# The last tile of a cross-attention and the first of the causal attention laid into each other

**Trace summary.** How to read it: one execution, slowest core, us unless ns; L and a number is a source line. 1 busy time by engine, 2 the same in 40 slices (tenths; PEclk the granted TensorE clock), 3 DMA queues, 4 the chain that set the end, 5 groups by cost and what they waited for, 6 DMA issues and landing times.

```text
span 1364.9 us, 30121 instructions
## 1 busy us (share of the span) xinstructions
PE 1231.6 (90%) x12488; PEld 827.3 (61%) x12488; DVE 809.4 (59%) x1801; ACT 659.7 (48%) x1110; POOL 155.2 (11%) x180
## 2 busy tenths in 40 slices
PE   5996997999999999999999999999986998429997
PEld 2674775555656666666666666666664565416664
DVE  2443885565467677767777677677764687511111
ACT  2331332333266666666666666666663554202222
POOL 0000000000010100101010010101002221042222
PEclk9997997999999999999999999999998998659999
DMA  8677000100190000000000000000002664022221
GB/s 301 267 293 225 1 1 1 48 0 0 49 261 26 26 26 2 26 26 26 26 25 13 15 25 26 26 26 2 1 2 71 205 205 155 31 82 37 43 42 13
DMA packets 47039, 91.36 MB, mean 67 GB/s; under 512 B 7490, under 2 KB 38594, under 8 KB 43588
## 3 DMA queue, kind: packets, MB, share of 16 engines
q1 hardware_dynamic: 41572, 84.63, 18.8%
q0 software_dynamic: 4080, 4.22, 1.9%
q10 hardware_dynamic: 1264, 0.72, 0.2%
HBM read 70.19 MB, written 20.28 MB: 66 GB/s over the span
## 4 chain that ended last, share of the span: by engine, by line
PE 63%; issue 24%; DVE 6%; ACT 3%; DMA 2%; POOL 1%; SPq 1%; POOLq 0%; DVEq 0%; ACTq 0%
PE psA L1824 10%; PE psS L1811 8%; PE psC L1838 7%; PE psD L1772 6%; PE psD L1779 6%; PE psS L2096 6%; PE psB L1824 4%; PE psB L1766 2%; PE psC L2114 1%; PE psB L2114 1%; PE psB L1532 1%; ACT arena L809 1%; PE psD L1532 1%; POOL moe_slots L626 1%; SPq L378 1%
## 5 line engine op out<-in xcount | busy, mean ns | idle before, releaser
L1217 DVE TENSOR_SCALAR_CACHE_REDUCE arena<-psS 128x1604 f32<-128x1604 f32 x128 | 234.1, 1829 | 160.4 <-PE psS L1811 160.3
L802 ACT ACTIVATE arena<-arena,least 128x1604 f32<-128x1604 f32 x128 | 209.0, 1633 | 29.2 <-DVE arena L1217 29.2
L1824 PEld LDWEIGHTS psA<-ident,arena 128*128 128x128 f32 x1024 | 114.6, 141 | 98.2 <-issue 68.6
L1824 PE MATMUL psA<-ident,arena 128*128 128x128 f32 x1024 | 162.7, 281 | 6.6 <-ACT arena L809 5.8
L809 ACT ACTIVATE arena<-psA 128x512 f32<-128x512 f32 x128 | 76.5, 597 | 108.4 <-PE psA L1824 108.4
L1811 PE MATMUL psS<-relbuf,region 32*128 32x400 f32 (+1 forms) x1024 | 122.2, 546 | 0.6 <-ACT relbuf L790 0.6
L1838 PE MATMUL psC<-arena 128*32 128x128 f32 (+1 forms) x3328 | 115.5, 275 | 1.0 <-DVE cT L1241 1.0
L1824 PE MATMUL psB<-ident,arena 128*128 128x128 f32 (+1 forms) x640 | 112.7, 274 | 0.0
L1772 PE MATMUL psD<-region,x_wk 128*32 128x401 f32 x984 | 105.5, 500 | 0.8 <-DVE arena L1211 0.7
L796 ACT ACTIVATE relbuf<-psD,x_k 128x401 f32<-128x401 f32 x120 | 71.5, 596 | 66.9 <-PE psD L1772 66.9
L1779 PE MATMUL psD<-x_wv,region 128*128 128x256 f32 (+1 forms) x390 | 101.5, 380 | 0.0
(11 more groups left out here) (359 smaller groups left out, 1938.9 us busy)
## 6 DMA issues: line engine op xcount, KB each, us to landing
arena<-in_ctx SPq DMA_DIRECT2D x8, 1664.0 KB, 6.9
arena<-in_ctxT SPq DMA_DIRECT2D x8, 1601.0 KB, 10.2
arena<-in_L_ffn_w SPq DMA_DIRECT2D x8, 1536.0 KB, 6.6
region<-in_ctxT SPq DMA_DIRECT2D x16, 600.0 KB, 4.2
moe_slots<-region SPq DMA_DIRECT2D x1, 9159.0 KB, 34.8
rel_scratch<-relbuf SPq DMA_DIRECT2D x18, 256.0 KB, 2.0
relbuf<-rel_scratch SPq DMA_DIRECT2D x64, 64.0 KB, 2.0
region<-in_ctxT SPq DMA_DIRECT2D x16, 200.5 KB, 2.5
```

Of the source, the lines that this page charges most:

```text
L802: act.activation(p4[p % 2], p4[p % 2], ACT.Exp, bias=least4[:, p % 2:p % 2 + 1], scale=-1.0, accum_out=total4[:, j, p:p + 1]).then_inc(sem ...
L1217: ts(p4[p % 2].rearrange("p (r k) -> p r k", r=QTR), psS[:, :].rearrange("p (r k) -> p r k", r=QTR)[:, :, 0:WQ], -1.0, None, ALU.mult, ALU ...
L1824: ins = pe.transpose((psA, psB)[g % 2][0:KEYS4[k], i_ * P:(i_ + 1) * P], p4[p % 2][:, k * P:k * P + KEYS4[k]], ident[:])
```

**Starting point.**

| what | value |
|---|---|
| time, median of 3 runs | 1374.12 us (1371.23 to 1377.18) |
| the profiled execution, its own time | 1366.71 us |
| its span in the trace | 1364.9 us |
| TensorE matmul (PE) busy | 1231.6 us, 90% of the span |
| VectorE (DVE) busy | 809.4 us, 59% |
| ScalarE (ACT) busy | 659.7 us, 48% |
| GpSimd (POOL) busy | 155.2 us, 11% |
| mean granted TensorE clock | 0.959 |
| last weighted values of the cross-attention | 107.95 to 111.01 us |
| normalisation of the first causal tile | 114.35 to 116.27 us |

**Reference program.**

```python
# x: (16, 64, 256), ctx_512: (16, 1601, 128)
x = x + _L0_xattn_ref(_layernorm(x, axis=-1), ctx_512, ctx_512, Wq, bq, Wk, bk, Wv, bv)
x = x + _L0_attn_ref(_layernorm(x, axis=-1), ...)      # 16 heads, causal, rotary, one null key
...
# _L0_xattn_ref: one head
q, k, v = query @ Wq + bq, key @ Wk + bk, value @ Wv + bv
out = softmax(q @ k.T) @ v
# _L0_attn_ref: scores of 8 plain and 8 rotated columns per head
scores = where(mask, (qs @ ks.T) * sem_scale + (qg @ kg.T) * geo_scale, -1e9)
out = (softmax(scores) @ v).reshape(b, t, H * v_hd) @ wo
```

**Change tried.** GpSimd takes the root of the first causal tile's variance right behind those of the cross-attention, and clears the value blocks once the last scores are made. VectorE normalises causal tile 0 inside cross-attention tile 6. TensorE turns it ahead of the last weighted values, projects it right behind them, and only then turns the last cross-attention rows (into psD in place of psB) and multiplies them by the value weights, after the causal values of tile 0. VectorE normalises causal tile 1 ahead of the queries and keys of tile 0, and adds the last cross-attention tile to x behind them. ScalarE's copies of the identity and the mask come ahead of the last tile. The new function `weighted` holds the matmuls that stood in TensorE's `tile`.

```diff
--- before.py
+++ after.py
@@ -531,7 +531,8 @@
             with pool.Fori(0, TILES) as t:
                 root(t + N1)
 
-            pool.wait_ge(sem("x1_done"), TILES)
+            root(N2)
+            pool.wait_ge(sem("x1_scores"), TILES)
             pool.wait_ge(sem("ld_const"), 7 * 16)
             clear_values(work2, 0)
 
@@ -541,7 +542,7 @@
                     ins = blockdiag(w["kbd"][:, 0, c], w["kT"][:, c, 0])
                 ins.then_inc(sem(pre + "_kbdG"), 1)
 
-            with pool.Fori(0, TILES) as t:
+            with pool.Fori(1, TILES) as t:
                 root(t + N2)
             with pool.Fori(0, TILES) as t:
                 root(t + N3)
@@ -708,8 +709,13 @@
             with act.Fori(0, TILES // 2 - 1) as i:
                 for s in range(2):
                     tile(i, s, 2)
-            for s in range(2):
-                tile(TILES // 2 - 1, s, 1 - s)
+            tile(TILES // 2 - 1, 0, 1)
+            act.wait_ge(sem("ld_const"), 7 * 16)
+            act.activation(ident_r[:], ident[:], ACT.Copy)
+            act.activation(causal_r[:], causal[:], ACT.Copy).then_inc(sem("a2_mask"), 1)
+            copy_norm(N2, twice=True, ps=psD[:, D:2 * D])
+            act.wait_ge(sem("x1_oT_ps"), TILES)
+            act.activation(oT[:, 0, :], psD[:, 0:P], ACT.Copy).then_inc(sem("x1_oT"), 1)
 
 
             def attn_turned(w, pre, t, banks):
@@ -745,11 +751,7 @@
                 if t + 2 < TILES:
                     copy_norm(t + (N2 + 2), twice=True, ps=psD[:, D:2 * D])
 
-            act.wait_ge(sem("ld_const"), 7 * 16)
-            act.activation(ident_r[:], ident[:], ACT.Copy)
-            act.activation(causal_r[:], causal[:], ACT.Copy).then_inc(sem("a2_mask"), 1)
             act.wait_ge(sem("g_set"), 2)
-            copy_norm(N2, twice=True, ps=psD[:, D:2 * D])
             values(0, first=True)
             copy_norm(N2 + 1, twice=True, ps=psD[:, D:2 * D])
             for t in range(TILES):
@@ -997,6 +999,8 @@
                 ch.restart()
                 dve.wait_ge(sem("x1_o"), t + 1)
                 ts(onat[:, 0:P], psC[:, 0:P], rsum[:, s:s + 1], None, ALU.mult).then_inc(sem("x1_on"), 1)
+                if left == 1:
+                    norm(0, N2)
                 if left > 0:
                     turned(t + 1, 1)
                 dve.wait_ge(sem("x1_y"), t + 1)
@@ -1016,9 +1020,10 @@
             with dve.Fori(0, TILES // 2 - 1) as i:
                 for s in range(2):
                     tile(i, s, 2)
-            for s in range(2):
-                tile(TILES // 2 - 1, s, 1 - s)
-            dve.wait_ge(sem("x1_done"), TILES)
+            tile(TILES // 2 - 1, 0, 1)
+            ch(dve.reciprocal(rsum[:, 1:2], sums[:, 1:2]))
+            dve.wait_ge(sem("x1_o"), TILES)
+            ts(onat[:, 0:P], psC[:, 0:P], rsum[:, 1:2], None, ALU.mult).then_inc(sem("x1_on"), 1)
 
 
             def key_blocks(w, pre, both=False):
@@ -1087,10 +1092,11 @@
                 tt(onat[:].rearrange("p (h d) -> p h d", d=DH), vnx[:].rearrange("p (h d) -> p h d", d=DH),
                    bc(rsum[:, 0:H], 2, DH), ALU.mult).then_inc(sem("a2_on"), 1)
 
-            norm(0, N2)
-            queries_keys(0)
             dve.wait_ge(sem("xnT_ps"), N2 + 1)
             norm(1, N2 + 1)
+            queries_keys(0)
+            dve.wait_ge(sem("x1_y"), TILES)
+            tt(xt(TILES - 1), xt(TILES - 1), psC[:, D:2 * D], ALU.add).then_inc(sem("x1_done"), 1)
             for t in range(TILES):
                 tile(t)
             result(TILES - 1)
@@ -1574,12 +1580,8 @@
                                            ident[:])
                     ins.then_inc(sem("x1_pT"), 1)
 
-            def tile(i, s, left):
+            def weighted(i, s):
                 t = i * 2 + s
-                if left > 0:
-                    scores(*after(i, s, 1), t + 2 if left > 1 else None)
-                if left > 1:
-                    queries(t + 2)
                 pe.wait_ge(sem("x1_ptA"), t * 2 + 2)
                 pe.wait_ge(sem("x1_ptB"), t * 2 + 2)
                 pe.wait_ge(sem(f"ld_values1_{s}"), i * 16 + 16)
@@ -1588,6 +1590,14 @@
                         r = slice(j * LQ, (j + 1) * LQ)
                         ins = mm(psC[r, 0:DC], pt1[0:KEYS[k], k, r], c1[s][0:KEYS[k], j, k, :], start=k == 0, stop=k == KT - 1)
                 ins.then_inc(sem("x1_o"), 1)
+
+            def tile(i, s, left):
+                t = i * 2 + s
+                if left > 0:
+                    scores(*after(i, s, 1), t + 2 if left > 1 else None)
+                if left > 1:
+                    queries(t + 2)
+                weighted(i, s)
                 if left > 1:
                     width(t + 2)
                 pe.wait_ge(sem("x1_on"), t + 1)
@@ -1613,8 +1623,10 @@
             with pe.Fori(0, TILES // 2 - 1) as i:
                 for s in range(2):
                     tile(i, s, 2)
-            for s in range(2):
-                tile(TILES // 2 - 1, s, 1 - s)
+            tile(TILES // 2 - 1, 0, 1)
+            turn_norm(N2, psD[:, D:2 * D])
+            weighted(TILES // 2 - 1, 1)
+
 
 
             def values_of(ps, wv, k):
@@ -1701,13 +1713,17 @@
                     content(t + 1)
 
             pe.wait_ge(sem("ld_w2"), 8 * 16)
-            turn_norm(N2, psD[:, D:2 * D])
             projected(0)
+            pe.wait_ge(sem("x1_on"), TILES)
+            pe.transpose(psD[:, 0:P], onat[:, 0:P], ident[:]).then_inc(sem("x1_oT_ps"), 1)
             values_of(psS[:, 0:512], a2_wv, 0).then_inc(sem("a2_v"), 1)
+            pe.wait_ge(sem("x1_oT"), TILES)
+            mm(psC[:, D:2 * D], oT[:, 0, :], x1_wv, start=True, stop=True).then_inc(sem("x1_y"), 1)
             turn_norm(N2 + 1, psD[:, D:2 * D])
             pe.wait_ge(sem("a2_mask"), 1)
             mask(0)
             content(0)
+            pe.wait_ge(sem("x1_done"), TILES)
             for t in range(TILES):
                 tile(t)
             attn_turned_out("a2", TILES - 1, psD)
```

**Outcome.** Faster: a run takes 0.78% less time than it did.

The changed kernel takes 1361.09 us (median of 11 runs, 1354.87 to 1366.79) against 1371.31 us for the kernel before in the same comparison (11 runs, 1369.00 to 1377.18). The ratio is 0.9922 with a 95% interval of 0.9903 to 0.9941, so 10.7 us less (8.1 to 13.3).

A forecast was written before the change was run, and what follows sets the result against it. The prediction took one chain of small dependent steps, not any engine's work, to bound the kernel around the change. The sum was 1374.1 less 13.9 = 1360.2 us, taken as 1360.5, range 1356 to 1366.

The forecast's parts named there:

- The early normalisation fits into an idle gap: End of cross-attention: VectorE's first causal normalisation fills its 1.92 us wait before the copy at 106.30, which hardly moves.
- The projections follow at once, at full clock: TensorE's causal projections start right after the last value product, near 111.1 us, and take 4.0 us, to 115.1.
- The second normalisation hides beside the projections: VectorE normalises causal tile 1 while TensorE projects, then does queries, keys and blocks in 5.25 us, to 120.4.
- The last addition to x: One VectorE step adding the last cross-attention tile to x, claimed to hide under the scores of causal tile 0.
- The scores of tile 0 at full clock, 1.8 us, ending at 122.2: Score product of causal tile 0 on TensorE: estimated 1.8 us, ending at 122.2 instead of 136.13, 13.9 us less.
- Everything later only shifts: All work behind the scores of causal tile 0 was claimed only to shift, keeping the 13.9 us gain.
- Late code or weights starve TensorE: Rival: late instructions or weights stall TensorE's unbroken run and the clock falls again; time 1374 us; within 0.5% given 0.05.

**Why the prediction was right, and where its sum was off.**

The forecast was 1360.5 us, from 1374.1 less 13.9. The kernel takes 1361.09 us. The direction and the range held, and so did the main mechanism: TensorE's work of the causal attention follows the cross-attention without the long waits. That the time came within 0.6 us of the forecast is luck, as two errors cancelled. The kernel before came out at 1371.31 us in the larger comparison, 2.8 us below the 1374.1 that the sum started from. And the measured gain is 10.7 us (8.1 to 13.3), 3.2 us less than the 13.9 of the sum.

**The main cause.** The kernel is faster because TensorE no longer waits for the chain from the last cross-attention tile to the first causal one. That chain was the output row, addition to x, variance, root, normalised rows, turn and copies: the projections started at 118.16 us and now start at 111.03, right behind the last weighted values. Two more waits went with it: the second causal normalisation no longer stands between the keys and the scores of tile 0, and the last cross-attention rows no longer stand ahead of the projections. In what follows, "the distance" is the time from the start of the last weighted values of the cross-attention to the null-key scores of causal tile 2. It was 52.49 us and is 41.77. With the clock held at full speed (mask matmuls that change nothing, written into the idle gaps) the old order needs 47.98 us and the new one 38.51. The order is thus worth 9.5 us. The old order lost 4.5 us by the clock and the new one still loses 3.3, so the clock gives 1.2 us more. These parts add up to the 10.7 us saved in the trace by construction; that the measured times give 10.7 as well is an independent check of the total. Each part is read from one execution. Read on to the first turn of the next stage, 10.6 of the 10.7 us are the order and next to nothing the clock (the old order lost 4.5 and the new one 4.4). So the order carries the gain by either reading, and only the small net share of the clock is uncertain.

**The early normalisation fits into an idle gap: right.** VectorE's copy moved from 106.30 to 106.49 us, and as much as 0.17 us of that was there before the normalisation began; the last weighted values started at 108.03 instead of 107.95. With this move alone, the other two undone, the distance fell by 7.7 us and the kernel took 1364.03 us (ratio 0.9964, 0.9947 to 0.9981, so 2.6 to 7.3 us less).

**The projections follow at once, at full clock: right.** They took 3.8 us (111.03 to 114.86), where 4.0 us and an end at 115.1 were forecast. With the last rows turned and multiplied ahead of them instead, they started at 112.86 and the distance grew by 1.8 us; the measured time of that kernel, 1359.04 us in 5 runs, does not tell it from the changed one.

**The second normalisation hides beside the projections: right.** It ran from 112.11 to 114.03 us, and the key blocks ended at 120.16, where 120.4 was forecast. Put back behind the keys, it made the distance 3.7 us longer (1364.07 us, ratio 0.9953, 0.9932 to 0.9973). The last addition to x, forecast to hide under the scores, ran from 120.07 to 120.48 us beside their start at 120.30. The gains of the moves depend on each other. With the last rows ahead of the projections the second normalisation's move was worth only 1.3 us, and with the second normalisation late the last rows' move cost 0.7 us instead of gaining 1.8.

**The scores of tile 0 at full clock, 1.8 us, ending at 122.2: this term was wrong.** They took 2.93 us, from 120.30 to 123.23: 1.0 us of the forecast gain is missing here. The null-key columns behind them took 1.02 us in place of 0.61. TensorE had idled 2.5 us ahead of the scores, waiting for VectorE's key blocks. The sum priced this idle gap as if it cost nothing, though the granted clock behind the gap of 3.6 us in the kernel before was known to be low (0.66 over 113 to 123 us).

**Everything later only shifts: wrong.** The projections of tile 1, at full clock before the change, fell into the low stretch and took 3.76 us in place of 2.03. The scores of tile 0 end 12.5 us earlier than before (124.18 against 136.67), but those of tile 1 start their null-key columns only 10.6 earlier (137.61 against 148.25). The score product lost 1.0 us, the null-key columns 0.4 and the projections 1.9; together they make the 3.3 that were missing. Filling the gap shows that it was the cause. The clock fell in all four traces with the early normalisation where TensorE idled 2.5 to 5.4 us here, and in neither of the two where masks filled the gap. With three more masks ahead of the scores of tile 0 the product, the null-key columns and the first half of the projections took 1.94, 0.61 and 2.03 us; the clock then fell in the next tile behind a gap of 1.4 us and half the loss came back. With that gap filled too, the clock stayed at 1.00 and the distance was 14.0 us shorter than in the kernel before, the sum as forecast. That kernel took 1356.45 us in 4 runs (ratio 0.9894, 0.9860 to 0.9928); the times alone do not tell it from the changed kernel (0.9922, 0.9903 to 0.9941), so the 3.3 us are shown by the traces.

The granted clock over 121 to 128 us of the changed kernel was 0.51, so TensorE spent nearly those 7 us at 1.2 GHz. The Trainium skill (TensorE: Matmul & The Clock Gate, section "HAM oscillation — how this bites in real kernels") charges such a stretch with its length times (1 - 1.2/2.4). By that the loss is an estimate of 3.5 us, and the traces agree with 3.26.

**Late code or weights starve TensorE: this did not come about.** The prediction named that as the way to no gain at all, 1374 us. The DMA engines were full there (share 1.07 over 111 to 118 us), yet TensorE was busy for 6.82 of those 7 us. Filling the gaps with still more instructions removed the losses instead of adding any.

**What to carry to other kernels.**

At a seam between two stages, look for the chain of small steps that the next stage's first large matmul waits for. Lay it into idle gaps of the last tile, and move what nobody waits for behind that matmul. Then price the clock on both sides: a shortened idle gap can still make it fall, and the operations that pay may be ones that ran at full clock before, a tile later. Compare distances between two instructions in the traces when the whole time scatters by several microseconds.

**What the runs showed of the hardware.**

- The granted clock did not follow the length of a single gap. A gap of 1.41 us ahead of causal tile 1's scores was followed by a fall when the larger gap before it was filled in the new order (product 3.51 us). One of 1.41 us at the same place in the kernel before and one of 1.54 us in the changed one were not (1.94 us both). Nor was one of 1.40 us in the old order with its larger gaps filled (1.94 us), so a filled gap ahead of it does not explain the fall either. What decides between them stays open; no run here isolates it.
- Even where the instructions are the same, the clock can differ from trace to trace. Over 20 to 50 us, far ahead of everything that was changed, it was 1.00 in four of the eight traces (the kernel before among them) and 0.94 in the other four (the changed kernel among them); twelve score matmuls there took 3.0 us in the kernel before and 4.4 in the changed one. So the clock's share of a difference that one execution shows may not come in every execution.
- The low clock also lasted differently long. With the second causal normalisation back behind the keys it was down until about 131.8 us and the projections of tile 1 took 3.66 us; with the last cross-attention rows ahead of the projections of tile 0 as well, they ran at full clock (2.03 us). So adding work ahead of the projections of tile 0 gained 0.7 us there (distance 44.82 against 45.50).
- The fall came after the work had resumed: in the changed kernel TensorE started again at 120.30, and the granted clock over 120.3 to 124.2 us was 0.60, while over 118 to 120.3, the idle stretch itself, it was still 1.00.
- Mask matmuls written over and over, 0.5 us for each pair at full clock, were enough to hold the clock at 1.00 across gaps of 2.5, 3.6 and 5.4 us, though 0.7 to 1.3 us of each stayed idle. They cost nothing where TensorE waited anyway: with six pairs ahead of the first causal turn in the old order, the projections started 9.91 us after the start of the last weighted values, against 10.21 in the kernel before.
